# A four-layer graph network on one core: POOL waits for each gathered group to land before it begins the next

## What was changed

At the start of every group but the first of a round, POOL also waits until all 8 tiles of the group just ahead have landed. The waits that were there stay.

```diff
+            def rows_landed(R, g):
+                pool.wait_ge(r_land[g % NS], landed(R, 0, g))
+
...
             for g in range(NG):                                  # round 1
                 if g >= AHEAD:
                     pool.wait_ge(s_msg[(g - AHEAD) % 2], (g - AHEAD) // 2 + 2)
+                if g:
+                    rows_landed(R0, g - 1)
                 gather_group(g, xw_rows, srci, slots)
...
                 if g >= NEAR:                                    # round 2
                     pool.wait_ge(r_seg[(g - NEAR) % 2], nwin * (R1.g0 + (g - NEAR) // 2 + 1) + 1)
                     pass_waits(pool)
+                if g:
+                    rows_landed(R1, g - 1)
                 gather_group(g, ht_rows, reli, slots)
...
                 if g >= NEAR:                                    # round 3
                     pool.wait_ge(m_h[(g - NEAR) % 2], nwin * ((g - NEAR) // 2) + 2)
                     pass_waits(pool)
+                if g:
+                    pool.wait_ge(r_land[(g - 1) % NS], wide_landed((g - 1) // NS))
                 for j in range(TPG):
                     pool.indirect_dma_start(wide[g % NS][:, j, :], None, axt_rows[:, :],
```

## The program it belongs to

```python
# x: (6250, 128); src, dst: (100000,), sorted by dst
def L0(x):                                   # round 1 gathers rows of x @ W
    msg = (x @ W)[src] * (edge_attr @ edge_w)
    return segment_sum(msg, dst) + b
def L1(x):                                   # round 2 gathers rows of ht
    ht = einsum('ni,rio->nro', x, weight)    # 8 relations
    return relu(segment_sum(ht[src, edge_type] * edge_weight[:, None], dst) + bias)
def L2(x):                                   # round 3 gathers rows of x's two products
    h = gelu(concatenate([x[src], x[dst]], -1) @ mlp_w1 + mlp_b1)
    ew = sigmoid(h @ mlp_w2 + mlp_b2)[:, 0]
    ...                                      # degrees, self loops, norm
    return segment_sum((x @ conv_w)[src] * norm[:, None], dst) + conv_b
def L3(x):                                   # four passes of x + neighbours, two products each
    ...
x = layernorm(x + L0(x)); x = layernorm(x + L1(x)); x = layernorm(x + L2(x)); x = layernorm(x + L3(x))
```

## Baseline

| what | before |
|---|---|
| time, median of 3 runs | 4900.38 us |
| profiled execution: own time, span | 4896.21 us, 4894.4 us |
| busy: PE, DVE, POOL | 3447.1, 2384.9, 2414.3 us |
| POOL's indirect DMAs of round 1, start of the first and of the last | 82.0 and 1089.9 us |
| of round 2 | 1143.5 and 2168.7 us |
| of round 3 | 2210.9 and 3194.0 us |

### One profiled run, no edit

The page is one execution under the profiler, slowest core; times in us unless marked ns, Lnnn a source line. Parts: engine busy times, 40 slices in busy tenths (PEclk is TensorE's granted clock), DMA queues, the critical chain, the costliest instruction groups (busy, mean ns, idle before and its releaser), DMA issues. The chain is left out here.

```text
span 4894.4 us, 67074 instructions
## 1 busy us (share of the span) xinstructions
PE 3447.1 (70%) x22480; PEld 2266.6 (46%) x22480; DVE 2384.9 (49%) x5699; ACT 1328.4 (27%) x3055; POOL 2414.3 (49%) x2412
## 2 busy tenths in 40 slices
PE   3888888885677776763333333366769999999996
PEld 3555555553455454442222222266755555555554
DVE  6655555554556656545555555557761030311303
ACT  1232223331222222223444444446650010100101
POOL 3777777765777777767777777721100000000001
PEclk8999999997888888885555555579889999999998
DMA  3334444442333333326777777766667858577674
GB/s 104 107 119 123 121 126 131 132 126 88 92 99 101 93 99 102 103 82 177 199 200 197 197 199 198 200 228 236 234 223 295 309 213 313 219 302 296 226 307 145
DMA packets 509164, 863.97 MB, mean 177 GB/s; under 512 B 111675, under 2 KB 284775, under 8 KB 508868
## 3 DMA queue, kind: packets, MB, share of 16 engines
q1 hardware_dynamic: 345136, 545.24, 31.8%
q0 software_dynamic: 90496, 189.62, 15.5%
q10 hardware_dynamic: 73236, 125.49, 7.0%
HBM read 632.93 MB, written 227.18 MB: 176 GB/s over the span
## 5 line engine op out<-in xcount | busy, mean ns | idle before, releaser
L1607 PE MATMUL psS<-big,xsb 128*128 128x448 f16 x2744 | 971.5, 354 | 16.2 <-issue 8.4
L1607 PE MATMUL psA<-big,xsb 128*128 128x448 f16 x2744 | 971.0, 354 | 0.0
L742 POOL DMA_INDIRECT big<-ht_rows,reli x784 | 787.5, 1004 | 274.9 <-issue 229.2
L742 POOL DMA_INDIRECT big<-xw_rows,srci x784 | 770.2, 982 | 309.1 <-issue 238.6
L772 POOL DMA_INDIRECT big<-axt_rows,srci x784 | 745.6, 951 | 263.4 <-issue 232.4
L1351 PE MATMUL psS<-big 128*128 128x128 f32 x3136 | 514.0, 332 | 310.9 <-DMA big<-ht_rows,reli 309.3
L1351 PEld LDWEIGHTS psS<-big 128*128 128x128 f32 x3136 | 483.4, 243 | 381.2 <-DMA big<-ht_rows,reli 345.7
L1487 PE MATMUL ps<-identh,xsb 128*128 128x128 bf16 x784 | 101.3, 310 | 548.2 <-DVE xsb L2100 548.2
L805 POOL DMA_DIRECT2D x_rows<-y x12 | 11.4, 946 | 960.1 <-DVE y L2358 935.7
L2315 DVE SCALAR_TENSOR_TENSOR acc<-psS,invs,acc 128x448 f32 x56 | 38.3, 684 | 913.0 <-PE psA L1607 913.0
L871 ACT CAST xsb<-ps 128x416 f16<-128x416 f32 x392 | 198.2, 506 | 757.0 <-PE ps L1388 757.0
(11 more groups left out here) (277 smaller groups left out, 5018.4 us busy)
## 6 DMA issues: line engine op xcount, KB each, us to landing
big<-A_rows SPq DMA_DIRECT2D x112, 2744.0 KB, 13.2
A_rows<-xsb ACTq DMA_DIRECT2D x196, 416.0 KB, 2.6
xg_rows<-big SPq DMA_DIRECT2D x98, 512.0 KB, 3.8
big<-xg_rows SPq DMA_DIRECT2D x98, 512.0 KB, 3.7
marks_rows<-big SPq DMA_DIRECT2D x98, 354.0 KB
big<-marks_rows SPq DMA_DIRECT2D x98, 354.0 KB, 4.5
big<-srcq_list SPq DMA_DIRECT2D x98, 256.0 KB
ht_rows<-big ACTq DMA_DIRECT2D x28, 512.0 KB
```

Of the source, the lines that this page charges most:

```text
L742: pool.indirect_dma_start(ring[g % len(ring)][:, j * D:(j + 1) * D], None, table[:, :], bass.IndirectOffsetOnAxis(ap=lists[:, g * TPG + j: ...
L1607: m = pe.matmul(sums, xs[:, t, k, :], Aring[:, r, :, t, :], start=(t == 0), stop=(t == NB - 1))
```

## On the chip

The edit cost 15.9% of the run time.

The changed kernel takes 5677.81 us, the median of 8 runs (5669.23 to 5685.86), beside 4898.53 us before: a ratio of 1.159, 95% interval 1.1577 to 1.1603, or 779 us more. The profiled execution's span is 5667.1 us, 772.7 us above the one before.

The account below looks back on a forecast made before the run. The prediction took POOL's issuing of indirect DMAs to bound all three gather rounds. It added 291 pauses x 1.8 us = 524 us to 4900 us for 5424 us, and predicted 5420 us, 5330 to 5540.

Parts of the forecast that it names:

- The mechanism: All three gather rounds: POOL's issuing of indirect DMAs bounds them; the change puts each group's landing before the next group's first issue.
- The term that was mis-sized: Between groups in all three rounds: POOL's own pause taken as 2.1 us, 1.8 us more than now, 291 times, 524 us.
- the range: Whole kernel: 5330 to 5540 us around a predicted 5420 us.
- nearer to the changed kernel: Last group's landing, 2.0 us from issue end to DVE's reader, taken as closer since nothing is issued behind it.
- The 10 us that the prediction wanted back: POOL's DMAs that DVE now stretches may meet the pause instead, giving some 10 us back.
- The clock of PE: Rounds 1 and 2: PE, busy for a smaller share, may clock below 0.97 and 0.82; no time given.
- A PE that had become the bound: If PE, with 12 us for a group's work, becomes the bound in part, that adds to the loss; no size given.
- The way to no change: POOL's issue entries hide the landing, so nothing is added and time stays about 4900 us; chance of the same 0.02.

## Afterwards

### Why the prediction was wrong in size

The mechanism was right as far as it went. POOL's issue of indirect DMAs sets the length of all three gather rounds, and the change puts each group's landing between its last issue and the next group's first, on that path. This is the main cause of the measured 779 us, and a run shows it: with the same waits set one group further back, so that a group is always in flight, the kernel took 4898.33 us, the time of before. The changed kernel's rounds are 766 us longer, and of this 739 us are the pauses themselves: 97 x (2.20 + 1.77 + 3.65) us above the 0.30 of before. The forecast had 524 us for them.

The term that was mis-sized is the pause. The prediction read the landing off the end of round 3 in the kernel before, 1.7 to 2.0 us, and took one figure, 1.8 us added, for all 291 pauses.

- Round 2 bore it out in the mean: 2.08 us of pause, 1.77 added. Single pauses there reach 3.8 us, and why was not tried.
- Round 3, where the figure had been read, was off most: 3.95 us, 3.65 added. This makes 179 us more than foreseen and alone takes the time out of the range. The step that failed is that the round's last group is "nearer to the changed kernel", since nothing is issued behind it: this holds for POOL, but not for the other transfers, which the sum put at nothing. The added pause itself moved them. In the kernel before, the store of the group ahead was issued 0.22 us behind a group's last issue. In the changed kernel a group starts only when the rows ahead of it have landed, so its last issue ends 9.9 us behind the reader of these rows instead of 8.3, while the store, which hangs on that reader's work, comes 7.7 us behind it (8.5 before). The store is thus 2.25 us ahead of the last issue's end, with three more transfers within 0.9 us of that end, and the rows land later: their last packet ends 3.33 us behind the last issue, and 1.34 with the four out of the way. With all four held back until the landing, round 3's pause was 1.96 us and the kernel took 5474.74 us; with only the three later and smaller ones held, 2.55 us and 5518.23 us. So of the 2.0 us about 1.4 go with the three and 0.6 stay with the store.
- Round 1 had 2.20 us added, 0.4 more than foreseen, and its issue took 23 us longer. About 0.5 us of each pause came from the order in which POOL tests its two waits: with the landing tested last the median pause was 1.88 us instead of 2.39, and 1.76 us were added in the mean. The kernel took only 18 us less, 5660.21 us, since issues that then started earlier in a DVE comparison lasted longer.

The 10 us that the prediction wanted back from issues that DVE stretches did not come: by POOL's busy time the entries of rounds 1 and 2 got 13.4 and 6.2 us longer, those of round 3 3.0 us shorter. The clock of PE, which the prediction thought might fall below 0.97 and 0.82 in rounds 1 and 2, fell to 0.88 and 0.79, but PE stayed off the path: its sums over gathered rows (line 1360 after, 1351 before) waited 432.2 us in all for round 2's rows, 309.3 us before. A PE that had become the bound would have waited less.

The way to no change, that the issue entries hide the landing, fell in the first pause of every round. It holds only for a landing that is one group older.

The Trainium skill, "DMA: Bandwidth & Descriptors", section "Anatomy of one DMA — SWDGE (gpsimd) path", gives about 2.0 us of fixed time to a DMA issued from GpSimd, most of it completion. The undisturbed pauses here, 1.9 us counted from the end of the last issue, are close to it. The same page, "Queues, rings and completion order", says that each DMA engine takes its queues in turn, packet by packet, and that a semaphore's increment lands only after every earlier write of that engine, across its queues. The longer landing beside four foreign transfers agrees with the first. The second does not show as what lengthened it: the semaphore's last packet ended within 0.04 us of the last rows, with the four transfers beside them and without. Whether the rows wait for their turn on the DMA engines or for the memory behind them is not shown.

### What to carry to other kernels

A wait for one's own last transfer costs its landing every time it leaves the queue empty, here about 1.6 us a group at best (a pause of 1.94 us in place of 0.30); one more group in flight made the same wait free. A latency read off the old trace holds for the old arrangement: before multiplying it by 291, ask which other transfers the new pause will move into that stretch, since what hangs on the landing roughly keeps its distance from it while the issue moves. Bulk transfers that can wait should be kept out of the few microseconds in which a landing is awaited: here this took 203 of the 779 us away.

### What the runs showed of the hardware

- A landing slows with what another queue moves beside its tail. From the end of round 3's last issue to the reader it took 1.7 us without, 2.3 us with one 512 KB store issued 2.26 us ahead of the last issue's end, 3.7 us with three more transfers of 48, 256 and 354 KB near that end. In these three cases the last packet of the rows ended 1.34, 1.94 and 3.33 us behind the last issue, and the semaphore and the reader followed at the same distance, so the rows themselves came late. The two small loads, issued 7.0 and 4.5 us ahead of that end, did not lengthen it: the pause was 1.94 us with them there, 1.96 with all four transfers behind the landing.
- The order of two waits of POOL was worth about 0.5 us here. With the landing tested first, in an instruction of its own ahead of the DMA, POOL's DMA started 0.71 us behind DVE's reader of the same rows; with it tested last, by the DMA itself, 0.24 us. (The edit also raises a semaphore between the two.)
- An issue of an indirect DMA that starts while DVE compares two operands in SBUF ends 0.82 us behind the comparison: started 0.15 us into the 1.22 us comparison it lasted 1.89 us, 0.63 us into it 1.41 us, in place of 0.94. Only an issue that started within the first 0.04 us of one kept its 0.94 us. Beside DVE's multiplication with an input in PSUM another kept its 0.94 us. The Trainium skill, "SBUF — State Buffer", section "Who interferes with whom", says that a DVE instruction with two SBUF inputs contends with a GpSimd instruction that reads SBUF, and one with at most one such input, outside certain modes, does not. The traces agree; that it is the reading of the row numbers from SBUF that is held up is not shown.
